# Layer 0 experts: hidden columns woven so that eleven blocks share one spread of the routing weights, beside shorter roundings of keys, values and MX weights

## The chip, the cores and the metric

One Trainium2 chip, all 8 cores. Every core runs the same program on its own 4 of the 32 sequences (256 tokens). The metric is device microseconds of the slowest core for one execution of the whole program.

## The reference, cut to what matters

The model has four layers, each a cross attention and a feed-forward part. The change lies in the feed-forward part of layer 0, a mixture of 32 experts of width 176, of which each token uses 6, beside a shared expert of width 352:

```python
scores = jax.nn.softmax(x @ gate_w.T, axis=-1)
topk_w, topk_i = jax.lax.top_k(scores, 6)
combine = zeros((T, 32)).at[arange(T)[:, None], topk_i].add(topk_w)
for e in range(32):
    h = jax.nn.silu(x @ wg[e]) * (x @ wu[e])
    acc = acc + h @ wd[e] * combine[:, e][:, None]
out = acc + jax.nn.silu(x @ swg) * (x @ swu) @ swd
```

The order of the hidden columns is free as long as gate, up and down use the same order, and the factor `combine[:, e]` may be multiplied in anywhere between silu and down. The result is multiplied by tanh of a gate and added to x.

While this part runs, the kernel already prepares operands of later layers that need nothing of x. Layer 2's attention rounds its keys and values to whole numbers: `s = max(max|k| / 127, 1e-8)` per head, `q = clip(round(k / s), -127, 127) * s`, the values the same over all keys. Layer 3's feed-forward weights are rounded to an MX format in blocks of 32: a shared power of two per block, each element rounded with two steps of mantissa and clipped to plus or minus 6 of that scale. Layers 1 and 2 have weights rounded to -1, 0 and 1.

## The kernel before, in words

`l0_ffn` has two stages. The first, `l0f_route`, makes the routing weights: `weightT` holds, for three bf16 parts of each of the 32 weights, a row over the 256 tokens (96 x 256). The second, `l0f`, is the loop that all of this is about.

All hidden columns stand in one row: 32 x 176 = 5632 routed ones and 352 shared ones, cut into NB = 47 blocks of 128, the last of 96. The first RB = 44 are routed. For block b, TensorE (PE) makes gate (`ps_g`) and up (`ps_u[..., 0, :]`), each 128 hidden columns by 256 tokens in float32 with two steps over the 256 inputs (L1122; each shows as four instructions). For routed blocks a third product (L1126) spreads the routing weights over the block: `expert_of` is a 96 x 5632 matrix of ones and zeros that says to which expert a column belongs, so `ps_u[..., 1, :]` holds, for each column and token, the weight of the column's expert. ScalarE (ACT) makes silu of the gate into `half` (L1153). VectorE (DVE) multiplies `half` by up (L1165) and then by the spread weights into `hid` (L1168); shared blocks take the gate of x instead (L1170). PE then adds `hid` times the down rows to `ps_y` (L1134), two blocks later. `half` and the PSUM tiles have two places (DEPTH), `hid` three (HID). PE waits for `hid` of block b - 2 before it starts gate and up of block b. At the end DVE adds `ps_y` to X (L1173).

`expert_of` is written by a copy on ACT at the very start of the program (L428). The host lays the weights out before the launch (`laid_out`).

The weights come in groups of two blocks into a ring of four (`load_weights`, L971 to L976), issued by SyncE (SP) when the down products of the group four before are done. SP also issues, in the same queue and in order, everything else that is moved: the transposing DMAs of finished keys, values and MX weights (`turns`), and loads for later layers (`Ahead.sync`): at block 8, 20 and 32 a matrix of layer 2's feed-forward, at block 12 the third MX matrix after waiting for two finished MX parts, at block 34 layer 1's attention weights.

`Ahead` is the work for later layers. After its own part of block b each engine does what tables written by hand give to that block:

```python
ROUND_VALUES_AT = (0, 11)
KEYS_AT = ((1, 2, 3, 4, 5), (6, 7, 8, 9, 10), (9, 12, 13, 14, 15), (15, 17, 18, 19, 20), (21, 22, 23, 24, 25), (26, 27, 28, 29, 30), (30, 32, 33, 34, 35), (35, 37, 38, 39, 40))
MX_AT = ((0, 4, 5, 6, 7, 8), (8, 10, 12, 13, 14, 15), (17, 18, 19, 20, 21, 22), (23, 25, 26, 27, 28, 29), (31, 32, 33, 34, 36, 37), (37, 39, 40, 41, 42, 43))
```

A unit of keys (8 of them, u) is a projection on PE at its first block (L697) and four parts on DVE at the other four: part 0 reads PSUM and finds the scales (L884 to L888), part 1 divides, rounds by adding and taking away a large number and clips (L890 to L892), part 2 multiplies the scale back (L894), waits until the transposes of the unit before have read `k_parts`, and takes off a first bf16 part (L900, L901), part 3 takes off the second and third (L903 to L905). The two halves of the values (o) are searched for their maximum on DVE (L859), scaled and shifted on ACT (L775), clipped on DVE (L867, part 5) and shifted back on ACT (L781). An MX piece (6, i) of 128 x 1024 has six parts on DVE: exponents (L538, L539), limits and a floor (L544 to L546, L924), two steps of rounding by a large number (L926, L928), the upper clip (L930), and the lower clip, which writes the bf16 tile `mx` (L939 for i < 4 in two instructions that also reorder, L942 otherwise) after the transposes of the piece before have read it. ACT makes sums and the ternary roundings (L804 to L822). `Steps` (link) puts a semaphore between dependent DVE instructions.

## Time and profile before

| | us |
|---|---|
| median of 3 runs (lowest, highest) | 660.66 (659.59, 668.08) |
| profiled execution | 663.06 |
| its span on the slowest core (core 7) | 661.3 |
| spans of the 8 cores | 650.1 to 661.3 |
| mean granted TensorE clock of the cores | 0.840 to 0.848 |

The loop of the stage `l0f` takes from 183.6 us to 349.8 us on core 7. PE, DVE, ACT and POOL are the compute engines, PEld is PE's weight load beside a running product, SPq, PEq and DVEq are sequencers. Times in a timeline count from the start of the span. In a timeline row the first number is the start, the second the duration; the bracket at its end holds how long the engine sat idle before it and what ended that. Of a row of merged instructions (x4) the duration is that of all.

### The profile page before, as it was taken

How to read it: one execution, taken by the hardware profiler on the slowest of the kernel's cores; microseconds unless marked ns; L12 is line 12 of the kernel's file. 1: busy time of each engine (PE TensorE's matmuls, PEld its weight loads, DVE VectorE, ACT ScalarE, POOL GpSimd, SP SyncE). 2: the span in 40 equal slices, each digit the busy share in tenths (PEclk: the TensorE clock that was granted, in tenths of full speed). 3: DMA queues.
4: the chain of work that ended last, by engine and by line, in shares of the span. 5: the costliest groups of instructions: out<-in, count | busy, mean ns of one | idle time of the engine just before them, and what ended most of it. 6: DMA issues, size and time to landing. Idle time of an engine off the chain costs nothing. (4 is left out here: it accounts for less than half of the span.)

```text
span 661.3 us, 9386 instructions; the slowest of 8 cores (650.1 to 661.3 us)
## 1 busy us (share of the span) xinstructions
PE 518.1 (78%) x2984; PEld 361.9 (55%) x2984; DVE 469.1 (71%) x1188; ACT 359.0 (54%) x833; POOL 54.8 (8%) x96
## 2 busy tenths in 40 slices
PE   0899999997999887999986768677887634596643
PEld 0688888875478765887874466322222221264511
DVE  4577777775479999899875635588888828348365
ACT  6577777772374266534633434688989824123221
POOL 1122222220100000000002251000000000000000
PEclk9999999997999999999998969955555557687856
DMA  8502222450726949977931081089899932000000
GB/s 240 191 1 97 96 97 96 146 158 0 230 76 177 250 100 246 227 170 188 272 68 32 1 275 49 1 168 171 152 161 162 150 75 55 0 1 1 0 1 16
DMA packets 130657, 76.04 MB, mean 115 GB/s; under 512 B 100560, under 2 KB 126256, under 8 KB 129456
## 3 DMA queue, kind: packets, MB, share of 16 engines
q1 hardware_dynamic: 130608, 75.44, 47.4%
q8 instruction: 24, 0.39, 0.2%
q14 instruction: 25, 0.20, 0.1%
HBM read 51.57 MB, written 0.26 MB: 78 GB/s over the span
## 5 line engine op out<-in xcount | busy, mean ns | idle before, releaser
L2119 ACT ACTIVATE l2x_r<-l2x_ps_s,l2x_shift,l2x_q_scale 128x512 int16<-128x512 f32 (+1 forms) x96 | 87.2, 914 | 15.8 <-DVE l2x_shift L2150 14.5
L2134 DVE TENSOR_REDUCE l2x_top<-l2x_ps_s 128x1 f32<-128x512 f32 (+1 forms) x96 | 79.7, 863 | 14.2 <-PE l2x_ps_s L2086 13.9
L2086 PE MATMUL l2x_ps_s<-KT,l2x_QT 64*128 64x512 bf16 x128 | 66.9, 600 | 24.0 <-ACT l2x_r L2119 21.7
L1122 PE MATMUL l0f_ps_g<-HT,l0f_up 128*128 128x256 f32 (+1 forms) x188 | 49.7, 387 | 14.8 <-DVE l0f_hid L1168 9.8
L319 PE MATMUL l0x_ps<-l0x_w_buf,l0x_xs 128*128 128x256 f32 (+1 forms) x256 | 51.9, 347 | 8.7 <-ACT l0x_xs L448 6.5
L1153 ACT ACTIVATE l0f_half<-l0f_ps_g 128x256 f32<-128x256 f32 (+1 forms) x47 | 17.9, 380 | 64.4 <-PE l0f_ps_g L1122 64.4
L319 PEld LDWEIGHTS l0x_ps<-l0x_w_buf,l0x_xs 128*128 128x128 f32 x256 | 41.9, 202 | 15.2 <-issue 5.7
L1122 PE MATMUL l0f_ps_u<-HT,l0f_up 128*128 128x256 f32 (+1 forms) x188 | 49.0, 384 | 0.0
L1134 PE MATMUL l0f_ps_y<-l0f_down,l0f_hid 128*128 128x256 f32 (+1 forms) x188 | 48.1, 379 | 0.0
L1122 PEld LDWEIGHTS l0f_ps_g<-HT,l0f_up 128*128 128x128 f32 (+1 forms) x188 | 34.0, 189 | 25.0 <-issue 8.2
L386 ACT ACTIVATE l0x_normal<-l0x_ps,l0x_shift,l0x_rstd 128x128 f32<-128x128 f32 x96 | 37.0, 455 | 10.4 <-DVE l0x_shift L471 10.4
L2086 PEld LDWEIGHTS l2x_ps_s<-KT,l2x_QT 64*128 64x128 bf16 x128 | 10.3, 104 | 57.6 <-ACT l2x_r L2119 54.1
L1122 PEld LDWEIGHTS l0f_ps_u<-HT,l0f_up 128*128 128x128 f32 (+1 forms) x188 | 35.9, 191 | 5.1
L1134 PEld LDWEIGHTS l0f_ps_y<-l0f_down,l0f_hid 128*128 128x128 f32 (+1 forms) x188 | 33.0, 190 | 7.0
L458 DVE BATCH_NORM_STATS2 l0x_stats<-l0x_ps 128x6 f32<-128x128 f32 x96 | 22.1, 286 | 20.0 <-PE l0x_ps L319 15.6
L299 POOL TENSOR_TENSOR l0x_rstd<-l0x_var,minus_half 128x3 f32<-128x3 f32 x32 | 27.2, 850 | 109.3 <-DVE l0x_var L464 109.3
L365 PE MATMUL l0x_ps<-l0x_p_buf,l0x_cat 128*128 128x256 f32 x128 | 33.7, 408 | 1.5 <-DVE l0x_cat L142 1.5
L2099 PEld LDWEIGHTS l2x_ps_o<-V,l2x_rT 128*128 128x128 f16 x512 | 16.2, 105 | 29.6 <-issue 29.6
L365 PEld LDWEIGHTS l0x_ps<-l0x_p_buf,l0x_cat 128*128 128x128 f32 x128 | 24.1, 198 | 6.7 <-DVE l0x_cat L142 1.9
L1165 DVE TENSOR_TENSOR l0f_half<-l0f_half,l0f_ps_u 128x256 f32<-128x256 f32 (+1 forms) x47 | 19.7, 420 | 9.9 <-PE l0f_ps_u L1126 4.5
L2099 PE MATMUL l2x_ps_o<-V,l2x_rT 128*128 128x16 f16 x512 | 19.0, 175 | 6.8 <-DMA l2x_rT<-l2x_r 6.8
L399 ACT ACTIVATE l0x_qT<-l0x_ps,small 128x256 f32<-128x256 f32 x32 | 18.1, 564 | 10.2 <-PE l0x_ps L332 10.2
(471 smaller groups left out, 1073.8 us busy)
## 6 DMA issues: line engine op xcount, KB each, us to landing
l0f_up<-in_l0f_up SPq DMA_DIRECT2D x23, 512.0 KB, 5.0
l0x_w_buf<-in_l_w SPq DMA_DIRECT2D x8, 1024.0 KB, 6.8
l0f_down<-in_l0f_down SPq DMA_DIRECT2D x23, 256.0 KB, 5.5
l0x_p_buf<-in_l_p SPq DMA_DIRECT2D x8, 512.0 KB, 8.3
l3x_wo<-in_l3x_o SPq DMA_DIRECT2D x1, 2048.0 KB, 12.9
CT<-in_ctxT SPq DMA_DIRECT2D x1, 1792.0 KB, 21.0
l1f_up<-in_l1f_upT SPq DMA_DIRECT2D x1, 1024.0 KB, 9.7
l1f_up<-in_l1f_gateT SPq DMA_DIRECT2D x1, 1024.0 KB, 14.0
```

What stands on the lines that cost most here:

```text
L299: nc.gpsimd.tensor_tensor(rstd[:, of(att)], var[:, of(att)], env.minus_half[:, of(att)], ALU.pow).then_inc(g("rstd_made"), 1)
L319: ins = mm(ps_ab[:, att, j:j + cnt, :], xs[:, LIN.index(lin), k, tile(m)], w[:, k, s0:s0 + cnt, :], start=(k == 0), stop=(k == KD - 1))
L365: ins = mm(ps_y[:, n, :], cat[:, m % DEPTH, c, :], p_buf[:, grp % RING, c, :], start=(m == 0 and c == 0), stop=(m == UNITS - 1 and c == 2 ...
L386: ins = nc.scalar.activation(normal[:, m % DEPTH, j, :], ps_ab[:, att, c, :], ACT.Identity, scale=rstd[:, j:j + 1], bias=shift[:, j:j + 1])
L458: nc.vector.bn_stats(stats[:, att * NORMS + c, :], ps_ab[:, att, c, :]).then_inc(g("counted"), 1)
L1122: ins = nc.tensor.matmul(ps, up[:, i % RING, 2 * k + w, j * P:j * P + r], HT[:, k, :], start=(k == 0), stop=(k == KD - 1))
L1134: ins = nc.tensor.matmul(ps_y[:, n, :], hid[0:r, s, n * P:(n + 1) * P], down[0:r, i % RING, j, :], start=(b == 0 and n == 0), stop=(b == N ...
L1165: nc.vector.tensor_tensor(half[0:r, s, :], half[0:r, s, :], ps_u[0:r, s, 0, :], ALU.mult).then_inc(half_made, 1)
L2086: ins = nc.tensor.matmul(bank_of(bank, width)[:, c:c + L2_BANK], QT[rows, h // PAIR, n * P:(n + 1) * P], KT[rows, h // PAIR, first + c:fir ...
L2099: ins = nc.tensor.matmul(ps_o[:, n, of_group * HD:(of_group + 1) * HD], rT[:, m % TURNS_OUT, t, :].bitcast(F16), V[:, t, h * HD:(h + 1) * ...
L2119: nc.scalar.activation(r[:, m % TURNS_OUT, first:first + width], bank_of(bank, width), ACT.Exp, scale=q_scale[:, n, h:h + 1], bias=shift[: ...
L2134: nc.vector.tensor_reduce(top[:, m % DEPTH, k:k + 1], bank_of(bank, width), AX.X, ALU.max).then_inc(topped, 1)
```

## The change

The hidden columns of the routed experts are woven on the host: experts go in four sets of 8, and a block of 128 columns holds 16 columns of each of the 8 experts of its set. All 11 blocks of a set then have the same spread of weights. The spread is made by PE in blocks 0 to 3 only, one per set (`expert_of` shrinks to 96 x 512), copied by DVE out of PSUM into `share` in SBUF, and DVE multiplies `half` by it before it waits for up; the product with up writes `hid`. Shared blocks take one instruction in place of two. PE's gate products of block b wait for silu of block b - 2, and only the up products for `hid` of block b - 2.

Beside it: the keys' division writes int16, whose conversion rounds, in place of the two instructions behind it; the last subtraction of part 3 writes the third bf16 part itself; the clip of the values goes; the second rounding step of the MX pieces writes `mx` (bf16, and reorders), both clips work on `mx` in place with limits in bf16, and the wait for the transposes of the piece before moves from the last part to the fourth.

```diff
@@ -607,15 +607,17 @@
...
-        self.work, self.shared = sb("work", [P, MX_WIDE]), sb("shared", [P, 3, MX_WIDE // MX_BLOCK])
+        self.limits = sb("limits", [P, 2, MX_WIDE // MX_BLOCK], BF16)
+        self.work, self.shared = sb("work", [P, MX_WIDE]), sb("shared", [P, 1, MX_WIDE // MX_BLOCK])
...
+        self.whole_keys = sb("whole_keys", [P, NT, D], I16)
...
-                 "scaled", "ternary0", "ternary1", "ternary2", "ternary3", "ternary4", "ternary5", "whole", "v_made", "v_copied", "v_step", "v_shifted", "v_clipped", "v_rounded",
+                 "scaled", "ternary0", "ternary1", "ternary2", "ternary3", "ternary4", "ternary5", "whole", "v_made", "v_copied", "v_step", "v_shifted", "v_rounded",
...
@@ -775,7 +777,7 @@
...
     def whole_values(self, act, o, half):
-        act.wait_ge(self.sem["v_clipped"], o + 1)
+        act.wait_ge(self.sem["v_shifted"], 2 * o + half + 1)
...
@@ -824,7 +826,7 @@
...
         for o, first in enumerate(ROUND_VALUES_AT):
-            if b - first in (0, 1, 2, 5):
+            if b - first in (0, 1, 2):
                 self.round_values(dve, o, b - first)
...
@@ -861,12 +863,8 @@
...
-        else:
-            dve.wait_ge(g["v_shifted"], 2 * (o + 1))
-            v = self.stage[:, o, :]
-            ts(v, v, ROUND + 127.0, ROUND - 127.0, ALU.min, ALU.max).then_inc(g["v_clipped"], 1)
-
-    K_LINKS = (3, 3, 3, 2)
+
+    K_LINKS = (3, 1, 3, 1)
...
@@ -875,7 +873,7 @@
...
-        heads = self.keys[:].rearrange("p n (h d) -> p (n h) d", d=L2_HEAD)
+        heads, whole = (v[:].rearrange("p n (h d) -> p (n h) d", d=L2_HEAD) for v in (self.keys, self.whole_keys))
         cuts = self.parts[:, :, :, 0:L2_PARTS * L2_HEAD].rearrange("p n h (a d) -> p (n h) a d", d=L2_HEAD)
...
@@ -887,11 +885,9 @@
...
         elif part == 1:
-            link(tt(heads, heads, wide(self.k_inv), ALU.mult))
-            link(ts(self.keys[:], self.keys[:], ROUND, -ROUND, ALU.add, ALU.add))
-            link(ts(self.keys[:], self.keys[:], 127.0, -127.0, ALU.min, ALU.max))
+            link(tt(whole, heads, wide(self.k_inv), ALU.mult))
         elif part == 2:
-            link(tt(heads, heads, wide(self.k_scale), ALU.mult))
+            link(tt(heads, whole, wide(self.k_scale), ALU.mult))
...
@@ -901,8 +897,7 @@
...
         else:
             link(nc.vector.tensor_copy(cuts[:, :, 1, :], heads))
-            link(tt(heads, heads, cuts[:, :, 1, :], ALU.subtract))
-            nc.vector.tensor_copy(cuts[:, :, 2, :], heads).then_inc(g["parts_made"], 1)
+            tt(cuts[:, :, 2, :], heads, cuts[:, :, 1, :], ALU.subtract).then_inc(g["parts_made"], 1)
...
@@ -911,7 +906,9 @@
...
-        low, high, least = (self.shared[:, j, :].unsqueeze(2).to_broadcast([P, blocks, MX_BLOCK]) for j in range(3))
+        low, high, least = (v.unsqueeze(2).to_broadcast([P, blocks, MX_BLOCK]) for v in (self.shared[:, 0, :], self.limits[:, 0, :], self.limits[:, 1, :]))
+        mx = self.mx[:]
+        by_row, by_column = (lambda v: v.rearrange("p (r k q) -> p k r q", k=KD, q=P)), (lambda v: v.rearrange("p (k r q) -> p k r q", k=KD, q=P))
         x, work = self.places[self.MX_PLACE[i // 2]][:, i % 2 * MX_WIDE:(i % 2 + 1) * MX_WIDE], self.work[:]
...
@@ -920,26 +917,31 @@
...
         elif part == 1:
-            mx_limits(nc, link, *(self.shared[:, j, :] for j in range(3)), MX_W_LARGEST)
+            of_block = lambda v: v if i >= 4 else v.rearrange("p (k r b) -> p r k b", k=KD, b=P // MX_BLOCK)
+            low_in = self.shared[:, 0, :] if i >= 4 else self.shared[:, 0, :].rearrange("p (r k b) -> p r k b", k=KD, b=P // MX_BLOCK)
+            link(nc.vector.tensor_scalar(self.shared[:, 0, :], self.shared[:, 0, :], 0.25, 2.0 ** -126, ALU.mult, ALU.max))
+            nc.vector.tensor_scalar(of_block(self.limits[:, 0, :]), low_in, MX_W_LARGEST, None, ALU.mult)
+            nc.vector.tensor_scalar(of_block(self.limits[:, 1, :]), low_in, -MX_W_LARGEST, None, ALU.mult)
             link(nc.vector.tensor_tensor(split(work), split(work), low, ALU.max))
         elif part == 2:
             link(nc.vector.scalar_tensor_tensor(out=x, in0=work, scalar=MX_W_ROUND, in1=x, op0=ALU.mult, op1=ALU.add))
         elif part == 3:
-            link(nc.vector.scalar_tensor_tensor(out=x, in0=work, scalar=-MX_W_ROUND, in1=x, op0=ALU.mult, op1=ALU.add))
-        elif part == 4:
-            link(nc.vector.tensor_tensor(split(x), split(x), high, ALU.min))
-        else:
             if i > 0:
                 dve.wait_ge(g["mx_turned"], self.MX_TURNS[i])
             if i < 4:
-                W = MX_WIDE // KD
-                by_row = lambda v, k: v.rearrange("p (r k b i) -> p k r b i", k=KD, r=W // P, i=MX_BLOCK)[:, k]
                 for k in range(KD):
-                    low_k = self.shared[:, 2, :].rearrange("p (r k b) -> p k r b", k=KD, r=W // P)[:, k].unsqueeze(3).to_broadcast([P, W // P, P // MX_BLOCK, MX_BLOCK])
-                    ins = nc.vector.tensor_tensor(self.mx[:, k * W:(k + 1) * W].rearrange("p (r b i) -> p r b i", r=W // P, i=MX_BLOCK), by_row(x, k), low_k, ALU.max)
-                ins.then_inc(g["mx_made"], 1)
+                    ins = nc.vector.scalar_tensor_tensor(out=by_column(mx)[:, k], in0=by_row(work)[:, k], scalar=-MX_W_ROUND, in1=by_row(x)[:, k], op0=ALU.mult, op1=ALU.add)
+                link(ins)
             else:
-                nc.vector.tensor_tensor(split(self.mx[:]), split(x), least, ALU.max).then_inc(g["mx_made"], 1)
+                link(nc.vector.scalar_tensor_tensor(out=mx, in0=work, scalar=-MX_W_ROUND, in1=x, op0=ALU.mult, op1=ALU.add))
+        elif part == 4:
+            link(nc.vector.tensor_tensor(split(mx), split(mx), high, ALU.min))
+        else:
+            nc.vector.tensor_tensor(split(mx), split(mx), least, ALU.max).then_inc(g["mx_made"], 1)
+
+
+SET_EXPERTS = 8
+OWN_ROWS = P // SET_EXPERTS
...
@@ -952,7 +954,9 @@
...
-    assert RB * P == ROUTED
+    SETS = E // SET_EXPERTS
+    OF_SET = RB // SETS
+    assert OF_SET * SETS * P == ROUTED
...
@@ -1088,10 +1092,11 @@
...
+            share = st.sb("share", [P, SETS, T])
...
@@ -1114,15 +1119,15 @@
...
-                        if b >= DEPTH:
-
-                            pe.wait_ge(hid_made, b - DEPTH + 1)
                         for w, ps in ((0, ps_g[0:r, s, 0:T]), (1, ps_u[0:r, s, 0, :])):
+                            if b >= DEPTH:
+
+                                pe.wait_ge(hid_made if w else silu_made, b - DEPTH + 1)
                             for k in range(KD):
                                 ins = nc.tensor.matmul(ps, up[:, i % RING, 2 * k + w, j * P:j * P + r], HT[:, k, :], start=(k == 0), stop=(k == KD - 1))
                             if w == 0:
                                 ins.then_inc(g_made, 1)
-                        if b < RB:
+                        if b < SETS:
                             ins = nc.tensor.matmul(ps_u[:, s, 1, :], expert_of[:, b * P:(b + 1) * P], weightT[:], start=True, stop=True)
                         ins.then_inc(up_made, 1)
...
@@ -1157,17 +1162,22 @@
...
                     for b in range(NB):
                         r, s = rows[b], b % DEPTH
+                        if b < SETS:
+                            dve.wait_ge(up_made, b + 1)
+                            nc.vector.tensor_copy(share[:, b, :], ps_u[:, s, 1, :]).then_inc(share_made, 1)
+                            dve.wait_ge(share_made, b + 1)
                         dve.wait_ge(silu_made, b + 1)
+                        if b < RB:
+                            nc.vector.tensor_tensor(half[:, s, :], half[:, s, :], share[:, b // OF_SET, :], ALU.mult).then_inc(half_made, 1)
+                            dve.wait_ge(half_made, b + 1)
                         dve.wait_ge(up_made, b + 1)
                         if b >= HID:
 
                             dve.wait_ge(down_made, b - HID + 1)
-                        nc.vector.tensor_tensor(half[0:r, s, :], half[0:r, s, :], ps_u[0:r, s, 0, :], ALU.mult).then_inc(half_made, 1)
-                        dve.wait_ge(half_made, b + 1)
                         if b < RB:
-                            nc.vector.tensor_tensor(hid[:, b % HID, :], half[:, s, :], ps_u[:, s, 1, :], ALU.mult).then_inc(hid_made, 1)
+                            nc.vector.tensor_tensor(hid[:, b % HID, :], half[:, s, :], ps_u[:, s, 0, :], ALU.mult).then_inc(hid_made, 1)
                         else:
-                            nc.vector.tensor_scalar(hid[0:r, b % HID, :], half[0:r, s, :], env.gates[0:r, 4:5], None, ALU.mult).then_inc(hid_made, 1)
+                            nc.vector.scalar_tensor_tensor(hid[0:r, b % HID, :], half[0:r, s, :], env.gates[0:r, 4:5], ps_u[0:r, s, 0, :], ALU.mult, ALU.mult).then_inc(hid_made, 1)
                         ahead.vector(dve, b)
...
@@ -2668,7 +2678,7 @@
...
         self.expert_of = self.routing.enter_context(nc.sbuf_tensor(
-            "expert_of", [self.PARTS * self.E, a["l0f_down"].shape[0] - a["L0_ffn_swd"].shape[0]], BF16))
+            "expert_of", [self.PARTS * self.E, self.E * OWN_ROWS], BF16))
...
@@ -2698,6 +2708,13 @@
...
+def woven(w):
+
+    experts, width = w.shape[0:2]
+    by_set = w.reshape(experts // SET_EXPERTS, SET_EXPERTS, width // OWN_ROWS, OWN_ROWS, D)
+    return by_set.transpose(0, 2, 1, 3, 4).reshape(experts * width, D)
+
...
@@ -2705,10 +2722,10 @@
...
-    hidden = lambda w, shared: np.concatenate([v.pop(w).transpose(1, 0, 2).reshape(D, -1), v.pop(shared)], axis=1)
+    hidden = lambda w, shared: np.concatenate([woven(v.pop(w).transpose(0, 2, 1)).T, v.pop(shared)], axis=1)
...
-    v["l0f_down"] = np.concatenate([v.pop("L0_ffn_wd").reshape(-1, D), v["L0_ffn_swd"]])
+    v["l0f_down"] = np.concatenate([woven(v.pop("L0_ffn_wd")), v["L0_ffn_swd"]])
```

## Rows read from the trace of the kernel before

**Rows 1.** Window view, the loop; columns: us, busy per engine (instructions), granted clock, DMA share, GB/s

```profile
183.60:349.80 166.20, 151.47 (x720) 124.85 (x720) 149.52 (x284) 83.55 (x188) 0.00 (x0) 0.99 0.71 173
```

**Rows 2.** Waits in 183.6 to 347.5 us; columns: us in total, times, longest

```profile
PE l0f_ps_g L1122 <- DVE l0f_hid L1168: 9.8, 11, 1.7
...
PE l0f_ps_g L1122 <- DMA l0f_down<-in_l0f_down: 3.6, 2, 2.0
DVE l0f_half L1165 <- PE l0f_ps_u L1122: 3.3, 2, 1.8
```

**Rows 3.** Timeline, blocks 16 to 22: SP's queue, DVE and PE

```profile
245.14 0.37 SPq L634 DMA_DIRECT2D l0f_stage<-in_L_ffn_w_down  x1
...
246.87 6.09 SPq L722 DMA_TRANSPOSE KT<-l0f_k_parts  x2
...
257.36 0.43 DVE L900 CAST l0f_k_parts<-l0f_keys 128x512 bf16<-128x512 f32 x1
...
261.74 1.13 PE L1122 MATMUL l0f_ps_g<-HT,l0f_up 128*128 128x256 f32 x4 [1.98 <-DMA l0f_down<-in_l0f_down]
...
267.29 0.69 DVE L884 TENSOR_TENSOR l0f_keys<-l0f_ps_ahead,l0f_k_bias 128x512 f32<-128x512 f32 x1 [0.99 <-PE l0f_ps_ahead L697]
```

**Rows 4.** Timeline, blocks 36 and 37

```profile
316.20 0.42 ACT L822 ACTIVATE l0f_junk<-l0f_stage 128x256 bf16<-128x256 f32 x1 [3.55 <-DMA l0f_stage<-in_l2f_outT]
...
318.27 0.42 DVE L1165 TENSOR_TENSOR l0f_half<-l0f_half,l0f_ps_u 128x256 f32<-128x256 f32 x1 [0.91 <-ACT l0f_half L1153]
```

**Rows 5.** Timeline, the gate of block 43

```profile
336.15 1.13 PE L1122 MATMUL l0f_ps_g<-HT,l0f_up 128*128 128x256 f32 x4 [0.53 <-DVE l0f_hid L1168]
```

**Rows 6.** DVE groups by line and shape; columns: busy us, mean ns, idle before

```profile
L1165 DVE TENSOR_TENSOR l0f_half<-l0f_half,l0f_ps_u 128x256 f32<-128x256 f32 (+1 forms) x47 | 19.7, 420 | 9.9 <-PE l0f_ps_u L1126 4.5 <-PE l0f_ps_u L1122 3.3 <-ACT l0f_half L1153 0.9
...
L890 DVE TENSOR_TENSOR l0f_keys<-l0f_keys,l0f_k_inv 128x512 f32<-128x512 f32 x8 | 5.5, 685 | 0.0
...
L930 DVE TENSOR_TENSOR l0f_stage<-l0f_stage,l0f_shared 128x1024 f32<-128x1024 f32 x4 | 4.9, 1222 | 0.1
...
L891 DVE TENSOR_SCALAR l0f_keys<-l0f_keys 128x512 f32<-128x512 f32 x8 | 3.4, 427 | 0.3
...
L905 DVE CAST l0f_k_parts<-l0f_keys 128x512 bf16<-128x512 f32 x8 | 3.4, 427 | 0.3
...
L867 DVE TENSOR_SCALAR l0f_stage<-l0f_stage 128x2048 f32<-128x2048 f32 x2 | 2.4, 1220 | 0.0
...
L141 DVE TENSOR_TENSOR l0x_yb<-l0x_yb,l0x_pow 128x512 bf16<-128x512 bf16 x16 | 6.8, 426 | 0.5
```

**Rows 7.** DVE timeline, two dependent instructions

```profile
272.05 0.43 DVE L891 TENSOR_SCALAR l0f_keys<-l0f_keys 128x512 f32<-128x512 f32 x1
...
272.52 0.43 DVE L892 TENSOR_SCALAR l0f_keys<-l0f_keys 128x512 f32<-128x512 f32 x1
```

**Rows 8.** PE weight loads, two neighbouring blocks with and two without the expert product

```profile
272.17 0.10 PEld L1126 LDWEIGHTS l0f_ps_u<-l0f_weightT,expert_of 96*128 96x128 bf16 x1
...
274.87 0.10 PEld L1126 LDWEIGHTS l0f_ps_u<-l0f_weightT,expert_of 96*128 96x128 bf16 x1
...
341.33 0.84 PEld L1122 LDWEIGHTS l0f_ps_g<-HT,l0f_up 128*128 128x128 f32 x4
...
343.92 0.81 PEld L1122 LDWEIGHTS l0f_ps_g<-HT,l0f_up 128*96 128x96 f32 x4
```

**Rows 9.** Timeline, ACT behind the copy of expert_of

```profile
11.42 1.02 ACT L434 ACTIVATE HT<-l0x_ps,small 128x256 f32<-128x256 f32 x2 [3.60 <-PE l0x_ps L373]
```

**Rows 10.** Window view, end of the stretch of rows 3

```profile
260.00:265.00 5.00, 3.27 (x11) 2.52 (x12) 4.83 (x9) 2.50 (x4) 0.00 (x0) 0.79 1.26 276
```

**Rows 11.** Waits of core 0 in the loop

```profile
DVE l0f_k_parts L900 <- DMA KT<-l0f_k_parts: 0.2, 1, 0.2
```

**Rows 12.** Window view, two stretches of the stage before the loop

```profile
100.00:120.00 20.00, 20.00 (x136) 17.74 (x135) 16.33 (x71) 15.44 (x45) 4.25 (x5) 1.00 0.21 79
...
140.00:160.00 20.00, 17.13 (x93) 13.90 (x93) 12.21 (x42) 11.71 (x36) 1.70 (x2) 0.83 0.04 13
```

More of the change, by code:

```diff
@@ L1090, in l0_ffn @@
             half, hid = st.sb("half", [P, DEPTH, T]), st.sb("hid", [P, HID, T])
+            share = st.sb("share", [P, SETS, T])
             ps_g, ps_u, ps_y = st.ps("ps_g", [P, DEPTH, 512]), st.ps("ps_u", [P, DEPTH, 2, T]), st.ps("ps_y", [P, NT, D])
             ahead.banks(st)
-            names = ("g_made", "up_made", "silu_made", "half_made", "hid_made", "down_made", "added")
-            g_made, up_made, silu_made, half_made, hid_made, down_made, added = (st.sem(s) for s in names)
+            names = ("g_made", "up_made", "silu_made", "share_made", "half_made", "hid_made", "down_made", "added")
+            g_made, up_made, silu_made, share_made, half_made, hid_made, down_made, added = (st.sem(s) for s in names)
             with st.block() as block:
```

## The prediction

> **What bounds the kernel now.** I read the granted clock of the cores first (no die stands apart), then the stretch of the window view that holds the loop over the 47 blocks, then the waits in it, then the timeline. The loop with its last addition takes 166.2 us, PE is busy for 151.5 of them and DVE for 149.5 [rows 1]. Two engines near 90% say nothing yet; the waits do. PE waits 9.8 us for `hid` and 3.6 us for weights; DVE, from its first block to block 44, waits for others in two places only, 0.99 and 0.91 us, and 3.3 us behind the last blocks [rows 2, 3, 4]. So DVE is the bound from block 0 to block 41: it works through its two multiplications per block and the work done ahead without a pause. From `hid` of block 41 (336.1 us) on, PE is the bound, since the work ahead has run out there and four blocks of gate, up and down remain [rows 5]. A step counts at full price where DVE is the bound, unless something with a clock of its own (a DMA) is only just in time there.
>
> **DVE: what goes.** Each dependent DVE instruction costs its duration and a small gap: L891 to L892 is 0.47 us from start to start for 0.427 busy [rows 6, 7].
> Keys: part 1 has three instructions (L890 0.685, L891 and L892 0.427 each) and keeps one; part 3 loses its cast (L905, 0.427). That is 3 x 0.47 = 1.4 us per unit, 8 units: 11.1 us with the rounding of the starts [rows 6, 7]. The remaining product writes int16, and part 2 reads int16. No row shows this. With one 4-byte operand left, I take the price of the f32 product, 0.685 [rows 6]; the ends are 0.43 (a 2-byte product of that width, L141) and 1.22 (twice as many elements, L930), so 16 instructions could give 4.1 us or cost 8.6; the row with the same shapes and one 4-byte operand is L890, hence 0. The last subtraction writes bf16 in place of f32: the same answer, 0.
> Values: the clip (L867, 1.22 us) goes twice, 2.5 us with gaps [rows 6]. ScalarE then waits only for itself.
> Blocks: two multiplications remain (`half` by `share`, then by `up`). L1165 costs 0.42 with one operand in PSUM; from SBUF alone I take the same, since the SBUF product L890 at 0.685 for 512 elements and L1165 at 0.42 for 256 lie 1.04 ns an element apart [rows 6]. The three shared blocks lose an instruction, but PE is the bound there: 0.
>
> **DVE: what comes.** Four copies of `share` out of PSUM, in blocks 0 to 3. No row has this copy; L1165 reads the same tile at 0.42, with the gap 0.46, so 4 x 0.46 = 1.8 us; at nothing it would be 0, at L890's price 2.9. They wait for the up and expert matmuls, and in these blocks the product ahead of `up` gains no time over before. The blocks stay DVE's.
>
> **MX weights.** The second rounding now writes `mx` (for i < 4 in two instructions, as L939 did) and the maximum becomes one: the two changes cancel. The clips at high and least now have bf16 operands, the limit being one element read 32 times. Today the same form in f32 takes 1.22 us (L930); a bf16 product with both operands read in order takes 0.426 for 512 elements against 0.685 in f32, so at that rate 1024 elements would save 2 x 0.26 = 0.53 us per clip, 12 clips [rows 6]. I take 1.22, the row with the same repeated operand; the other end is a rival. The Trainium skill, *VectorE: DVE Perf Modes*, section "The perf-mode tier table (the rule you actually need)", gives tensor_tensor with bf16 in SBUF twice the rate, by which the clips would be faster; *Vector Engine (DVE) Microarchitecture Reference*, section "5.1 Performance modes", adds that one element read 16 times as an operand of a two-source op ran at 1x on trn2. By the second the sum stands, by the first rival B holds; no row here decides. The wait for the previous transposes moves from the last part to the fourth, two blocks earlier: for i = 2 that is block 20, inside the stretch of the next part.
>
> **PE.** The period of a block is 2.70 us with the expert matmul and 2.59 without [rows 8], so 40 x 0.11 = 4.4 us of PE work goes. PE is not the bound before block 41, so it is worth nothing there; 151.5 - 4.4 = 147 us stays under the new loop. The gate matmuls of block b no longer wait for `hid` of b - 2, only for its silu. DVE is not short of input, so this is worth nothing either until the tail: there gate 43 (0.86 us) is done before `hid` 41 arrives, and the expert matmul of block 43 is gone: 0.97, call it 1.0 us [rows 5, 8]. ScalarE's long copy of `expert_of` at the start shrinks, but ScalarE sat idle 3.60 us after it for h_turned [rows 9]: 0. Host reordering costs no device time, and the DMAs keep their shapes.
>
> **What is late next.** This is where I choose. The MX load of the third matrix and the next weights are issued at 245.14 us, when DVE ends block 15 (SP had waited for it); behind them the key transposes of unit 2 hold SP's queue for 6.09 us, and the DMA engines are past full (share 1.26 at 260 to 265) [rows 3, 10]. PE gets weights for the gate of block 22 only at 261.74, then the clock and the key projection, and DVE waits 0.99 for it at 267.29 (block 22) [rows 3]. On core 0 DVE also waits 0.2 us at L900 (block 19, 257.4 us) for the transposes [rows 3, 11]. So everything from 245.14 to 267.29 hangs on transfers that start with DVE's block 15: what DVE saves in between (clip 1.25, unit 3 1.4, in all 2.65 us) turns into waits. In the same way the load of `l2f_out` lets ScalarE go only at 316.20, and DVE waits 0.91 for its silu at 318.27; the load was asked for at block 32, so unit 6 (1.4 us, blocks 33 to 35) is lost too [rows 4].
>
> **The sum.** Blocks 0 to 15: 3 units 4.2, one clip 1.25, copies -1.85: 3.6 us. Blocks 16 to 22: 0. Units 4 and 5: 2.8. Unit 6: 0. Unit 7: 1.4. Tail: 1.0. Together 8.8 us. The profiled execution took 663.06 us with a span of 661.3; it goes to 654.3 with a span of 652.5. It lies 2.4 us over the median of 660.66, so the median goes to 651.9. Later stages take the same time.
>
> **Rivals.** A: transfers keep pace. Their start depends on PE's and DVE's progress, and a queue that drains earlier also starts earlier. Then all of DVE's cut counts: 11.1 + 2.5 - 1.8 + 1.0 = 12.8, 647.9 us. Against it: two waits that are there already, at both places. B: the bf16 clips run at two elements per clock. Counted where DVE is the bound outside the two lost stretches: i = 0 and 1 four clips 2.1, i = 2 one 0.5, i = 3 two 1.1, i = 4 one 0.5, i.e. 4.2 more: 13.0, 647.7 us. C: once DVE is ahead, transfers bind everywhere behind block 15 (share 0.71 over the loop, mostly small packets); only 3.6 + 1.0 = 4.6 is left, 656.1 us. For it: PE already waits 3.6 us for weights; against it: more than half of that is one wait, the 1.98 at 261.74 [rows 1, 2, 3]. D, the slower side: the denser loop lowers PE's granted clock. PE's own 147 us outlasts the new loop of 157 once the mean is under 0.94; at the 0.83 that 140 to 160 us show it is 177, i.e. 12 us more than now: 673 us. Against it, 100 to 120 us: PE busy for 20.00 of 20 us on eight cores at 1.00, while 0.83 came with PE at 17.1 of 20 [rows 12]; a full engine kept 2.4 GHz here. The Trainium skill, *TensorE: Matmul & The Clock Gate*, section "Part 1: The HAM clock gate (the 'warmup' mystery)", states a peak-current limit of 13/16 once three cores of a die run dense matmuls; that would give 147/0.8125 = 181 us and 677. The rows of 100 to 120 us do not show it.
>
> **How the numbers follow.** Forecast 0.46, A 0.18, B 0.14, C 0.19, D 0.03. The range 646.5 to 657.5 takes in A, B and C with a margin for A and B together on one side; outside are D and the ends of the int16 price. A measurement of this kernel tells about 2% (13.2 us) from no change: under 647.4 lie half of B (0.07), a third of A (0.06) and 0.05 of the cases in which both come true, 0.18; over 673.9 part of D and a slow int16, 0.03; the rest, 0.79, lies within.
>
> **What would show it.** Right: no L891, L892, L905, L867 rows; DVE busy in the loop down by some 12 us to 138; the clips at 1.22; the int16 product at 0.69; a DVE wait of 2 to 3 us between blocks 19 and 22 for transposes or PE, and over 2 us at the silu of block 37; the granted clock of the loop still 0.99. Wrong: clips at 0.69 (B), these waits unchanged (A), new DVE waits on PE or DMA behind block 22 elsewhere (C), a clock under 0.94 (D), or int16 instructions over 0.8 us.

## The result, and the profile after

The changed kernel takes 657.11 us (median of 20 runs, 653.24 to 669.73). Beside it the kernel before took 663.53 (median of 20). The ratio is 0.992, 95% interval [0.989, 0.994], some 5.4 us less. That is a gain clear of the interval, though under 2%; 8.8 us were forecast. The ratios, and the means over executions in e1_again, use only executions in the faster of two states that the chip shows with each of these kernels; the medians use all. The time of 657.11 lies 0.4 us inside the upper end of the range (657.5) and 5.2 over the forecast of 651.9; 2.9 of these 5.2 us are the kernel before, which took 663.53 here and 660.66 when the forecast was worked out. The profiled execution took 657.06 us against 663.06, so 6.0 less.

Core view of the changed kernel: the slowest core is now core 4, the spans lie 11 us apart, and the granted clocks are alike on both dies.

```profile
core 0: 644.0 us, clock 0.842
...
core 4: 655.3 us, clock 0.839
...
die 0 (median of its cores): 648.7 us, clock 0.835
die 1 (median of its cores): 648.9 us, clock 0.838
```

Window view of core 4: the loop with its last addition (answers to [rows 1]), then blocks 15 to 22, 22 to 33 and 33 to 37, from `hid` to `hid`. Columns as in [rows 1].

```profile
184.60:344.80 160.20, 147.36 (x680) 125.47 (x678) 138.03 (x259) 83.20 (x188) 0.00 (x0) 0.98 0.71 180
239.70:264.10 24.40, 18.07 (x75) 14.97 (x74) 20.14 (x38) 16.01 (x30) 0.00 (x0) 0.93 0.77 201
264.10:301.50 37.40, 37.40 (x183) 33.14 (x182) 34.58 (x67) 16.74 (x38) 0.00 (x0) 1.00 0.71 188
301.50:316.10 14.60, 13.93 (x65) 11.95 (x64) 10.22 (x17) 7.48 (x17) 0.00 (x0) 1.00 0.96 271
```

DVE does 11.5 us less work in the loop and PE 4.1 less (12 and 4.4 were worked out), yet the loop is only 6.0 shorter. In blocks 15 to 22 DVE is busy for 20.14 of 24.40 us, and in 33 to 37 for 10.22 of 14.60. From 22 to 33 PE never stops. Waits of core 4 in 184.6 to 342.5 us (answers to [rows 2]):

```profile
PE l0f_ps_g L1127 <- DMA l0f_down<-in_l0f_down: 6.3, 2, 4.0
ACT l0f_junk L824 <- DMA l0f_stage<-in_l2f_outT: 5.8, 1, 5.8
...
DVE l0f_half L1171 <- ACT l0f_half L1158: 5.5, 2, 4.0
...
PE l0f_ps_u L1127 <- DVE l0f_hid L1178: 4.2, 5, 2.0
...
DVE l0f_k_parts L896 <- DMA KT<-l0f_k_parts: 1.3, 1, 1.3
DVE l0f_keys L882 <- PE l0f_ps_ahead L699: 1.2, 1, 1.2
```

PE waited 9.8 us for `hid` and 3.6 for weights; now it is 4.2 and 6.3. Timeline of core 4, blocks 15 to 22 (answers to [rows 3]): SP's queue, then PE, then DVE.

```profile
242.31 0.37 SPq L636 DMA_DIRECT2D l0f_stage<-in_L_ffn_w_down  x1
...
244.52 5.95 SPq L724 DMA_TRANSPOSE KT<-l0f_k_parts  x2
...
250.87 1.13 PE L1127 MATMUL l0f_ps_g<-HT,l0f_up 128*128 128x256 f32 x4 [2.35 <-DMA l0f_down<-in_l0f_down]
...
260.29 2.06 PE L1127 MATMUL l0f_ps_g<-HT,l0f_up 128*128 128x256 f32 x4 [3.98 <-DMA l0f_down<-in_l0f_down]
...
253.71 0.43 DVE L896 CAST l0f_k_parts<-l0f_keys 128x512 bf16<-128x512 f32 x1 [1.26 <-DMA KT<-l0f_k_parts]
...
262.87 0.43 DVE L1171 TENSOR_TENSOR l0f_half<-l0f_half,l0f_share 128x256 f32<-128x256 f32 x1 [1.51 <-ACT l0f_half L1158]
...
264.06 0.42 DVE L1178 TENSOR_TENSOR l0f_hid<-l0f_half,l0f_ps_u 128x256 f32<-128x256 f32 x1 [0.77 <-PE l0f_ps_u L1127]
265.73 0.69 DVE L882 TENSOR_TENSOR l0f_keys<-l0f_ps_ahead,l0f_k_bias 128x512 f32<-128x512 f32 x1 [1.25 <-PE l0f_ps_ahead L699]
```

DVE loses 3.5 us between `hid` 15 and `hid` 22, and 1.25 just behind. Before, the same chain (MX load asked for, to PE's late gate) ran from 245.14 to 261.74, 16.6 us [rows 3]; now it takes 18.0 (242.31 to 260.29). PE's pause of 3.98 us is followed by half the clock: the gate takes 2.06 us instead of 1.13. This is no new cost: the kernel before lost as much behind its late gate. Window view and PE's timeline of its core 7:

```profile
242.00:265.90 23.90, 19.70 (x84) 15.23 (x83) 22.94 (x43) 16.84 (x30) 0.00 (x0) 0.94 0.91 197
263.00:266.00 3.00, 3.00 (x9) 2.25 (x8) 2.86 (x6) 2.36 (x3) 0.00 (x0) 0.50 1.83 252
...
262.70 1.75 PE L1122 MATMUL l0f_ps_u<-HT,l0f_up 128*128 128x256 f32 x4
...
264.46 2.79 PE L697 MATMUL l0f_ps_ahead<-l0f_w_k,CT 128*128 128x256 f32 x8
```

Timeline of core 4, blocks 33 to 37 (answers to [rows 4]):

```profile
301.50 0.42 DVE L1178 TENSOR_TENSOR l0f_hid<-l0f_half,l0f_ps_u 128x256 f32<-128x256 f32 x1
...
304.31 0.47 SPq L640 DMA_DIRECT2D l0f_stage<-in_l2f_outT  x1
...
313.61 0.42 ACT L824 ACTIVATE l0f_junk<-l0f_stage 128x256 bf16<-128x256 f32 x1 [5.82 <-DMA l0f_stage<-in_l2f_outT]
...
315.69 0.42 DVE L1171 TENSOR_TENSOR l0f_half<-l0f_half,l0f_share 128x256 f32<-128x256 f32 x1 [4.03 <-ACT l0f_half L1158]
316.15 0.42 DVE L1178 TENSOR_TENSOR l0f_hid<-l0f_half,l0f_ps_u 128x256 f32<-128x256 f32 x1
```

The same of the kernel before, core 7, beside [rows 4]:

```profile
305.83 0.42 DVE L1168 TENSOR_TENSOR l0f_hid<-l0f_half,l0f_ps_u 128x256 f32<-128x256 f32 x1
...
307.04 0.47 SPq L638 DMA_DIRECT2D l0f_stage<-in_l2f_outT  x1
...
318.72 0.42 DVE L1168 TENSOR_TENSOR l0f_hid<-l0f_half,l0f_ps_u 128x256 f32<-128x256 f32 x1
```

From `hid` 33 to the request 2.81 us, to ScalarE 9.30, to `hid` 37 2.54: 14.65. Before it was 1.21 + 9.16 + 2.52 = 12.9. The load takes as long as it did. In both kernels a transpose of keys and two loads of weights stand ahead of it in SP's queue; they take as long as before while the blocks have become shorter, so the request comes later, counted in blocks.

DVE groups of core 4, with shapes kept apart (answers to [rows 6]); busy, mean ns, idle before:

```profile
L1171 DVE TENSOR_TENSOR l0f_half<-l0f_half,l0f_share 128x256 f32<-128x256 f32 x44 | 18.7, 424 | 6.8 <-ACT l0f_half L1158 5.5
...
L940 DVE TENSOR_TENSOR l0f_mx<-l0f_mx,l0f_limits 128x1024 bf16<-128x1024 bf16 x6 | 7.3, 1224 | 0.1
L938 DVE TENSOR_TENSOR l0f_mx<-l0f_mx,l0f_limits 128x1024 bf16<-128x1024 bf16 x6 | 7.3, 1222 | 0.1
...
L888 DVE TENSOR_TENSOR l0f_whole_keys<-l0f_keys,l0f_k_inv 128x512 int16<-128x512 f32 x8 | 5.5, 685 | 0.0
L890 DVE TENSOR_TENSOR l0f_keys<-l0f_whole_keys,l0f_k_scale 128x512 f32<-128x512 int16 x8 | 5.4, 681 | 0.0
```

The int16 instructions cost what the f32 product did, and the bf16 clips cost what the f32 clips did. All prices of instructions held. What did not hold is seen when the starts of `hid` (L1168 before, L1178 and L1180 after) are read from the timeline of each core and subtracted, in us:

```
                    0-15   15-22      22-33      33-37      37-41  41-46      0 to last addition
before, core 7      55.7   23.9       39.9       12.9       16.9   10.9       162.4
before, 8 cores     55.7   23.9-24.1  38.9-39.9  12.0-13.0  16.9   10.9       160.4-162.4
after, core 4       52.4   24.4       37.4       14.6       15.6    9.5       156.4
after, 8 cores      52.4   22.1-24.4  36.1-39.0  12.3-14.6  15.6    9.5       151.3-156.4
```

Where DVE or PE binds, all cores gain the same. In the two stretches with late transfers, and on to block 33, each core gains something else, and the slowest sets the time: the loops of the cores lay 2.0 us apart and now lie 5.1 apart. In the mean of the eight cores the loop fell by 7.1 us, from 161.2 to 154.1. Outside the loop nothing moved: the stretch behind it is 311.0 us in the mean of the cores after, 311.2 before. It differs from core to core, in both kernels, by more than the loop does (308.0 to 316.6 us), so the core with the longest loop need not be the slowest in all.

### The profile page after: what moved, and what is told of

The parts are those of the page before. It is cut to its first block and busy times, and to the rows that moved or that the text cites. A ratio compares the mean times of both kernels' runs of the same rounds, so it can differ in the third digit from the quotient of the medians.

```text
span 655.3 us, 9286 instructions; the slowest of 8 cores (644.0 to 655.3 us)
## 1 busy us (share of the span) xinstructions
PE 511.0 (78%) x2942; PEld 360.2 (55%) x2944; DVE 457.9 (70%) x1163; ACT 354.4 (54%) x833; POOL 54.8 (8%) x96
## 5 line engine op out<-in xcount | busy, mean ns | idle before, releaser
L1127 PE MATMUL l0f_ps_u<-HT,l0f_up 128*128 128x256 f32 (+1 forms) x188 | 50.5, 393 | 4.2 <-DVE l0f_hid L1178 4.2
L1127 PEld LDWEIGHTS l0f_ps_g<-HT,l0f_up 128*128 128x128 f32 (+1 forms) x188 | 35.9, 194 | 14.8 <-DMA l0f_down<-in_l0f_down 7.1
L2096 PEld LDWEIGHTS l2x_ps_s<-KT,l2x_QT 64*128 64x128 bf16 x128 | 10.3, 104 | 57.6 <-ACT l2x_r L2129 54.1
L1139 PEld LDWEIGHTS l0f_ps_y<-l0f_down,l0f_hid 128*128 128x128 f32 (+1 forms) x188 | 36.1, 193 | 5.1
L365 PEld LDWEIGHTS l0x_ps<-l0x_p_buf,l0x_cat 128*128 128x128 f32 x128 | 24.1, 198 | 6.7 <-DVE l0x_cat L142 1.9
L1171 DVE TENSOR_TENSOR l0f_half<-l0f_half,l0f_share 128x256 f32<-128x256 f32 x44 | 18.7, 424 | 6.8 <-ACT l0f_half L1158 5.5
## 6 DMA issues: line engine op xcount, KB each, us to landing
CT<-in_ctxT SPq DMA_DIRECT2D x1, 1792.0 KB, 21.2
l1f_up<-in_l1f_upT SPq DMA_DIRECT2D x1, 1024.0 KB, 11.5
```

Source lines behind the costliest of these rows:

```text
L365: ins = mm(ps_y[:, n, :], cat[:, m % DEPTH, c, :], p_buf[:, grp % RING, c, :], start=(m == 0 and c == 0), stop=(m == UNITS - 1 and c == 2 ...
L1127: ins = nc.tensor.matmul(ps, up[:, i % RING, 2 * k + w, j * P:j * P + r], HT[:, k, :], start=(k == 0), stop=(k == KD - 1))
L1139: ins = nc.tensor.matmul(ps_y[:, n, :], hid[0:r, s, n * P:(n + 1) * P], down[0:r, i % RING, j, :], start=(b == 0 and n == 0), stop=(b == N ...
L1171: nc.vector.tensor_tensor(half[:, s, :], half[:, s, :], share[:, b // OF_SET, :], ALU.mult).then_inc(half_made, 1)
L2096: ins = nc.tensor.matmul(bank_of(bank, width)[:, c:c + L2_BANK], QT[rows, h // PAIR, n * P:(n + 1) * P], KT[rows, h // PAIR, first + c:fir ...
```

## Experiments

All ratios are to the kernel before on the same chip, with 95% intervals; segments are those of the table above.

**e1_again.** The changed kernel once more. T, R and S in this and the next three expectations are the theory and the two rivals named here.

> The changed kernel once more, as the yardstick of the next three. In the profiles the loop (first hid to the last addition) took 160.4 to 162.4 us on the cores before and 151.3 to 156.4 after. Theory T (transfers): DVE's cut is real on every core, but from block 16 on the loop hangs on transfers whose delay differs from core to core, and the slowest core pays most. Then the mean of the core spans falls by about 7 us and the slowest core by 5 to 6: ratio 0.991 to 0.993. Rival R (lottery outside the loop): the slowest core is made by other stages, so its loss of gain has nothing to do with the loop; the same ratio here, the two differ in the next runs. Rival S (PE is the bound now): the same ratio, and every core's loop near 151 us or more by PE's own work of 147.

0.9915 [0.9885, 0.9945]. The segments of another execution: 15-22 21.2 to 24.4, 22-33 36.1 to 38.9, 33-37 12.2 to 14.8. The size and the spread of the cores belong to the kernel, not to one execution. In the mean of these executions the slowest core's span falls from 661.4 to 655.9 us and the mean span of the eight cores from 655.1 to 648.9: 5.5 and 6.2. So that the slowest core counts explains 0.7 us of what is missing, and the rest is missing on the average core too.

**e2_mx_load_later.** The load of the third MX matrix moved out of the stretch in which transfers are late.

```diff
-L2F_LOADS_AT, MX_LOAD_AT, MX_SECOND_AT, L1X_LOADS_AT = (8, 20, 32), 12, 2, 34
+L2F_LOADS_AT, MX_LOAD_AT, MX_SECOND_AT, L1X_LOADS_AT = (8, 20, 32), 24, 2, 34
```

> The changed kernel with the load of the third MX matrix asked for at block 24 in place of 12, so that SP doesn't stand before the weights of blocks 20 and 21 until DVE has ended block 15, and 1 MB less competes there. T: the waits of blocks 19 to 22 (1.26, 1.51, 0.77 and 1.25 us on core 4) and PE's two waits for weights (6.3 us) go for the most part; hid 15 to hid 22 goes from 22.1 to 24.4 us down to 21 to 21.6, the ratio to before to 0.988 to 0.990. R: the loop gets shorter, but the slowest core doesn't: 0.992. S: hid 15 to hid 22 stays above 22, 0.992.

0.9833 [0.9783, 0.9883], more than theory T expected. 15-22 takes 21.0 and 22-33 takes 36.1 on every core. Waits in the loop of core 0, the slowest in all (its loop, 148.7 us, is not; the longest is 152.1 on core 6):

```profile
PE l0f_ps_u L1127 <- DVE l0f_hid L1178: 6.6, 10, 1.9
ACT l0f_junk L824 <- DMA l0f_stage<-in_l2f_outT: 4.3, 1, 4.3
DVE l0f_half L1171 <- ACT l0f_half L1158: 1.1, 1, 1.1
```

PE's wait for weights is gone there, and with it those of DVE for transposes and for PE. 33-37 still takes 10.9 to 15.1 (core 6, where ScalarE waits 7.7 us for the load). So 24.4 = 21.0 + 3.5 of waits on core 4 of the changed kernel, and 37.4 = 36.1 + 1.25: one load at block 15 caused both. Of the 2.9 us that the changed arithmetic takes from 15-22 (23.9 to 21.0) nothing reached the slowest core, and 1.0 the mean of the cores.

**e3_sums_later.** ScalarE's sums over the late matrix, and what follows them, one block later; the MX load where it was.

```diff
-SUMS_AT, TOTALS_AT = (0, 2, 5, 16, 26, 36), (6, 28, 38)
+SUMS_AT, TOTALS_AT = (0, 2, 5, 16, 26, 37), (6, 28, 39)
-TERNARY_AT = (17, 12, 20, 29, 34, 40)
+TERNARY_AT = (17, 12, 20, 29, 34, 41)
```

> The changed kernel with the sums of the last layer 2 matrix one block later (37 in place of 36), their total at 39 and its ternary rounding at 41. ScalarE then makes silu 37 before it waits for the load asked for at block 32. T: DVE's wait for silu of block 37 (4.0 us on core 4) becomes under 1.5; hid 33 to hid 37 goes from 12.3 to 14.6 us to 12.0 to 12.8; the ratio to 0.989 to 0.991. R: 0.992 with a shorter loop. S: hid 33 to 37 stays at 12.1 at best by PE's own work (4 x 2.59 and a key projection 1.73), so at most 1.5 us on the slowest core.

0.9904 [0.9866, 0.9942]. 33-37 takes 10.6 on every core: 14.6 = 10.6 + 4.03, the wait in the timeline. That is below the 12.1 which rival S took as PE's floor. The whole gains nothing that can be measured beside the changed kernel: blocks 15 to 33 are as uneven as in it (15-22 21.6 to 24.1, 22-33 37.4 to 39.0), and on some cores 37-41 takes up to 17.5 and 41-46 up to 11.3.

**e4_both_later** and **e11_both_later_again.** Both edits, twice.

> The changed kernel with both moves. T: the loop takes 149.5 to 152 us on all cores, within 1.5 us of each other, and the ratio is 0.984 to 0.987, i.e. the 8.8 to 12.8 us of the forecast and of its rival A. R: the loop is even on all cores, and the ratio stays at 0.990 to 0.992. S: the loop is even, but not under 151, ratio 0.988.

> The changed kernel with both moves, as e4, once more: ratio 0.980 to 0.985 as in e4 (0.9825 [0.977, 0.9881]); 52.4, 21.0, 36.1, 10.6, 15.6 on every core and a tail of 9.6, or 11.3 to 12.9 where the granted clock falls to 0.50 behind PE's pause at block 36. If e4 was luck of the run: 0.988 or more.

0.9825 [0.977, 0.9881] and 0.982 [0.9759, 0.9882]; theory T had 0.984 to 0.987, within both intervals. In e4 blocks 0 to 41 are the same on all cores: 52.4, 21.0, 36.1, 10.6, 15.6 us; in e11 five cores show these and three up to 1.7 more in one or two segments. The tail 41-46 takes 9.6 on four cores of e4, 11.3 on one and 12.9 on three. Core 2 and core 0 of e4 show what differs. Timeline of PE on core 2 around its pause, and the window from there:

```profile
308.39 1.13 PE L1127 MATMUL l0f_ps_u<-HT,l0f_up 128*128 128x256 f32 x4 [1.67 <-DVE l0f_hid L1178]
309.36 3.14 PE L712 MATMUL l0f_ps_ahead<-l0f_w_sums,ones 128*128 128x1 f32 x16
312.35 2.05 PE L1139 MATMUL l0f_ps_y<-l0f_down,l0f_hid 128*128 128x256 f32 x4
314.20 1.91 PE L1127 MATMUL l0f_ps_g<-HT,l0f_up 128*128 128x256 f32 x4
...
309.36:315.90 6.54, 6.54 (x25) 5.83 (x24) 6.20 (x17) 0.00 (x0) 0.00 (x0) 0.52 1.17 221
```

The same on core 0:

```profile
309.82 1.13 PE L1127 MATMUL l0f_ps_u<-HT,l0f_up 128*128 128x256 f32 x4 [1.67 <-DVE l0f_hid L1178]
310.79 1.84 PE L712 MATMUL l0f_ps_ahead<-l0f_w_sums,ones 128*128 128x1 f32 x16
...
310.79:317.40 6.61, 6.61 (x40) 6.04 (x39) 6.27 (x17) 1.66 (x3) 0.00 (x0) 1.00 0.85 243
```

PE pauses for 1.67 us on both, before the up product of block 40, which waits for `hid` 38 (it starts at 307.91 on core 2; the expectation of e11 says block 36). `hid` 38 is late as DVE's work ahead behind `hid` 37 is the longest of all: a unit's part 0, the end of one MX piece and the start of the next, 5.7 us from the start of `hid` 37 to DVE's next multiplication. On core 2 the granted clock is 0.52 for the next 6.5 us, on core 0 it stays 1.00. At half clock PE falls behind, and as it sets the end from block 41 on, 3.3 us of the gain are lost there.

**e12_even_block_37.** e4, with the first step of the last MX part one block later, to take that pause away.

```diff
-(31, 32, 33, 34, 36, 37), (37, 39, 40, 41, 42, 43))
+(31, 32, 33, 34, 36, 37), (38, 39, 40, 41, 42, 43))
```

> The changed kernel with both moves, and the first step of the last MX part in block 38 in place of 37. DVE's work ahead in block 37 shrinks from 5.7 to 3.7 us, so PE no longer waits 1.67 us there (for hid 38). If that pause is what lets the granted clock fall near 310 us: tails 41-46 of 9.6 on all cores, in place of 9.6 to 13, loop 147.7 everywhere, and the slowest core some 2 us earlier than e4: ratio 0.976 to 0.981. If the clock falls without that pause: tails of 11.3 to 13 on some cores as in e4 and e11, ratio 0.982.

The tail 41-46 is 9.5 on all eight cores, no pause of PE over 0.9 us is left there and the clock stays up; the sixteen matmuls take 1.84 to 1.95 us. PE on core 0:

```profile
308.34 1.84 PE L712 MATMUL l0f_ps_ahead<-l0f_w_sums,ones 128*128 128x1 f32 x16
```

The loop is 147.4 to 147.7 on six cores, 148.5 and 149.7 on two (37-41 up to 17.4, with PE waiting 0.9 us for weights on core 1). In the total, 0.9822 [0.977, 0.9873], nothing shows beside e4: what the mechanism gives is smaller than what these runs can tell, and the ratio forecast, 0.976 to 0.981, is not confirmed.

**e5_moves_in_before.** Both moves in the kernel before, without the change.

> The kernel before with the two schedule moves alone (load of the third MX part behind block 24 in place of 12; last sums, totals and ternary parts one block earlier). If the freed transfers are worth time only because the change put DVE ahead of them: before waits 0.99 us in block 22 and 0.91 in block 37, so at most 1.9 us come back, ratio to before 0.997 to 1.000. If the moves are worth their 5 us to any kernel (and the change itself still its 6): ratio about 0.991. If later loads are late here, over 1.000.

1.0006 [0.9973, 1.0039]. The loop is 160.3 to 160.4 on all cores, 55.7, 23.9, 38.9, 12.0, 16.9, 10.9. In the total the moves are worth nothing that shows unless DVE has become shorter; in the loop they take away what was late already, up to 2.0 us (162.4 to 160.4 on core 7). It also gives the full lengths without late transfers, against which e4 stands: 160.3 to 147.7 on its four undisturbed cores, 12.6 us less.

**e6_spread_alone** and **e9_spread_with_moves.** The woven columns, the spread kept in SBUF and the gate's weaker wait; keys, values and MX as before. e9 adds both moves. The edits take whole parts of the two kernels, told here in words:

```diff
 class Ahead:   # as in the kernel before: K_LINKS, round_values, round_keys, the MX parts
...
 def l0_ffn:    # as in the changed kernel: woven blocks, share, its copy, the gate's wait for silu
```

> The kernel before with the woven columns, the spread of the weights kept in SBUF and the gate's weaker wait alone; keys, clips and MX arithmetic as in before. By my terms: copies +1.8 us on DVE, 4.4 us less on PE which is off the path, tail -1.0: +0.8 us, ratio 1.000 to 1.003. If PE shared the bound with DVE (the rival): up to 4.4 us less, ratio 0.993 to 0.996.

> The spread part alone (e6) with the two schedule moves. Transfers are loose here, so the segments are those of the engines: 57.1 for blocks 0 to 15 on every core (copies +1.4), 23.9, 38.9, 12.0, 17.0, and the tail 9.5 where no clock drop falls on it: loop 160.9 on every core, ratio 0.998 to 1.003 to before. If instead the spread costs transfers something of its own: over 162 on some cores and 1.004 or more, as e6.

1.0042 [0.9998, 1.0086] and 1.0022 [0.9988, 1.0057]. In both 0-15 takes 57.1 us, on one core of e6 57.4: 1.4 more, three copies of 0.46 (the fourth lies ahead of `hid` 0). 15-41 is as before on all cores of e9 and six of e6 (on two, 22-33 takes 40.2 and 41.3, and PE waits 5.1 and 6.7 us for weights; with the moves, in e9, this is gone), 41-46 is 9.5 on all cores of e6 (10.9 before). So 4.4 us less on PE are worth nothing ahead of block 41 here, as forecast. In e9 the tail is 9.9 on three cores and 11.6 to 13.2 on the others.

**e7_keys_alone** and **e10_keys_with_moves.** The other half: keys, values and MX as changed, the expert product in every block as before.

```diff
 class Ahead:   # as in the changed kernel: int16 keys, no clip of values, bf16 limits
...
 def l0_ffn:    # as in the kernel before: expert product per block, gate waits for hid
```

> The kernel before with the key, clip and MX arithmetic alone; the spread as in before. By the terms: DVE -11.1 - 2.5 = 13.6 us of work; counted where DVE is the bound 4.2 + 1.3 (blocks 0 to 15), 2.8 (units 4 and 5), 1.4 (unit 7), less what the transfers take back: 7 to 9 us, ratio 0.987 to 0.990. If PE's 151.5 us in the loop hold it up, 3 to 5 us, ratio 0.992 to 0.996.

> The key, clip and MX arithmetic alone (e7) with the two schedule moves. If transfers took what was missing: 51.5, 21.1, 36.1, 10.7, 15.6 on every core, with a tail of 10.9 to 12.5: loop 146 to 148.5, ratio 0.980 to 0.984. If PE's expert matmuls (still there in 40 blocks) bind once transfers are loose: 22 to 33 stays at 38.6 as in e7, loop over 149, ratio 0.985 or more.

0.9897 [0.9851, 0.9944] and 0.9812 [0.9753, 0.9872]. e7 has 0-15 at 51.5 (4.2 less) and transfers late in the same two places. In the total this half alone (0.9897) does what the whole change does (0.992): the woven columns bring nothing that these runs can measure. In e10 the loop is 148.9 us on four cores, up to 150.8 on the others. 22-33 takes 36.8 to 37.4, not the 38.6 of the rival. With the moves, then, on the cores least disturbed: nothing changed 160.3, spread alone 161.3, keys alone 148.9, both 147.7. The spread costs 1.0 alone (0.6 in e6, where the tail is 9.5 and not 9.9) and gives 1.2 beside the shorter keys. Of these 2.2 us between the two orders 0.7 lie in blocks 22 to 33 (36.8 in e10, 36.1 in e4; 38.9 with and without the spread when DVE is long): there PE is busy for all of e10's 36.80 us, so its expert product starts to matter once DVE is shorter. 0.5 lie in blocks 0 to 15 and the rest in the tail, where I give no cause. In total time no difference shows between e10 and e4.

**e8_gate_waits_hid.** The changed kernel with the old wait of the gate.

```diff
-                                pe.wait_ge(hid_made if w else silu_made, b - DEPTH + 1)
+                                pe.wait_ge(hid_made, b - DEPTH + 1)
```

> The changed kernel, with every gate waiting for hid of the block two before, as in before. By the prediction this costs only in the tail behind block 41: at most 1.0 us, ratio to before 0.992 to 0.994 (changed kernel 0.9915); blocks 0 to 41 as in the changed kernel. If the weaker wait matters in the loop, where PE comes late behind transfers: 2 to 4 us slower than the changed kernel, ratio 0.995 to 0.998.

0.992 [0.989, 0.9949], as expected if the weaker wait counts in the tail alone. 41-46 takes at least 10.3 us in place of 9.5. The rival's 0.995 lies at the end of the interval. The profiled execution (667.22) is the longest of its six, so I don't read its other stretches, which are longer too (33-37 up to 16.1).

## Why the prediction was off

*What bounds.* DVE to block 41, PE behind: right. e6 shows both sides, 1.4 us of DVE work counted in full, 4.4 of PE work nowhere ahead of the tail. "Worth nothing" ceases to be true once DVE is shorter: in the loop, 2.2 us between the two orders of adding it (+1.0 and -1.2), 0.7 of them in blocks 22 to 33, seen only with transfers out of the way.

*Prices.* Right: int16 at 685 and 681 ns, clips at 1222 and 1224, the new multiplication at 424, the copies at 0.46 with their gap. DVE's busy time fell by 11.5 us in the loop (12 forecast), to the 138 named. Rival B is out. The clips with one element read 32 times stay at the f32 price, which agrees with the sentence in section "5.1 Performance modes" of *Vector Engine (DVE) Microarchitecture Reference* in the Trainium skill.

*Blocks 0 to 15.* 3.3 less, 3.6 forecast. *Units 4 and 5* (22-33): 2.8 forecast, and 2.8 is what comes where nothing is late (38.9 in e5, 36.1 in e4). On the slowest core it was 2.5, which had started from 39.9; in the mean of the cores 1.4. *Blocks 37 to 41*: 1.4 for 1.4. *Tail*: 1.0 for 1.0 (41-46 less 1.4, the last addition 0.5 later).

*The step that failed* is the value 0 for blocks 16 to 22 and for unit 6: "everything from 245.14 to 267.29 hangs on transfers that start with DVE's block 15: what DVE saves in between [...] turns into waits". The mechanism and both places were right (e2, e3). The size was not, nor the end of the first stretch: I let the transfers start earlier and then take as long as before. On the slowest core the two stretches took 0.5 and 1.7 us longer than before. Blocks 22 to 33 were touched too, by 0.8 to 2.9 us over their 36.1 on seven of eight cores, and e2 shows that the same load did that. With the slowest core's terms the loop goes by -3.30 + 0.50 - 2.51 + 1.75 - 1.37 - 0.97 = -5.90, near the 6.0 of the two profiled executions. In the mean of the eight cores it goes by -3.3 - 1.0 - 1.4 + 0.9 - 1.4 - 1.0 = -7.1. There blocks 16 to 22 gained 1.0 against the 0 forecast, 33 to 37 lost 0.9, and the largest miss is the full price given to blocks 22 to 33 (1.4 for 2.8): the late transfers did not end at block 22.

For 33 to 37 the traces show where the extra came from: the request came 2.81 us behind `hid` 33 instead of 1.21 (SP's queue), the load took 9.30 for 9.16. For 15 to 22 they show 18.0 us of transfers for 16.6, of which a request 0.5 us earlier and 0.4 us less behind the gate take back a part: 0.5 more in all. Why the chain of transfers needed 1.4 us more was not tried. A share of 0.77 of the DMA engines' time over these blocks, against 0.91 before, speaks against full engines; the cause stays open.

*Rivals.* C came nearest in number (656.1) and was half right: transfers do bind past block 22, but not everywhere, 37 to 41 gained in full. A, all of DVE's cut, is what the change gives once the transfers are out of the way: 12.6 in the loop for 12.8 forecast, and 0.982 in total. D did not come: the clock in the loop is 0.98, and between blocks 22 and 33 PE is busy for 37.40 of 37.40 us at 1.00. The 13/16 that *TensorE: Matmul & The Clock Gate*, section "Part 1: The HAM clock gate (the 'warmup' mystery)", of the Trainium skill states for dense matmuls is not in these rows. It does occur ahead of the loop: cores 0 and 1 of the kernel before had 0.81 from 177 to 181 us.

*What to read next time.* The wait of 0.2 us of DVE on core 0 for transposes [rows 11] stood for a queue without slack; in the changed kernel it is 1.26 on core 4 and up to 2.3 on core 6. I treated it as an edge, not as a term of its own.

## What to carry to other kernels

When the bound engine gets shorter and a transfer already ends a wait in the profile, do not count that stretch as "no gain" and all behind it at full price: let its range reach below zero, since what stands in one DMA queue is asked for later in blocks and each core pays a different amount, of which the slowest counts. Look at once for loads that can move out of the stretch: one constant (12 to 24) was worth as much again as the whole change (0.9915 to 0.9833 on one chip), and both moves together nothing in the total without it (1.0006). Test the parts with and without such a move, because a part that costs time alone (the spread, +1.0 us in the loop) can be worth some beside the other (-1.2).
